# Eight-core two-layer transformer kernel: dummy matmuls between the steps taken out, two sequences interleaved anew

## The diff under test

All of `WARM_STEPS` goes; the 11 dummies ahead of the first step stay. The order of the lanes is new on all four compute engines. On TensorE the last step of block B, `rest` (the second down product for tiles 2 and 3, 16 matmuls with line 393), is split in two: `rest0` (three of the four slices) comes ahead of `down3`, `rest1` after `count`. The last output part of lane 1 is stored as two single tiles. The centring of `browc`, one row, moves from `centre2` to `centre1` on ScalarE.

```diff
-WARM_STEPS = {("turn", A, 0): 2, ("gturn", A, 0): 3, ("x2turn", A, 0): 2, ("hturn", A, 0): 3,
-              ("up0", A, 0): 1, ("turn", A, 1): 3, ("qk", A, 1): 1, ("carry", A, 1): 1,
-              ("hturn", A, 1): 1, ("turn", B, 0): 2, ("gturn", B, 0): 2, ("up0", B, 0): 5,
-              ("up0", B, 1): 1}
+WARM_STEPS = {}
 STEPS = {
     "tensor": (
...
-               "up0 up1 row down0 up2 up3 down1 down2 down3 count rest"),
+               "up0 up1 row down0 up2 up3 down1 down2 rest0 down3 count rest1"),
...
 TURNS_TAKEN = {
-    "tensor": ("00100010100100100011001110100110110000000100100010100101111101011110101010001111"
-               "1011011100000001010000111111111111"),
-    "vector": "0010100110010000011001001111001010110110010011001001110001111010101111",
-    "scalar": "00010100001011011101001000010010010011010110111011011110010000100011111111",
-    "gpsimd": "001010100101110000111001011001001111",
+    "tensor": ("01000100110000100010011110100110110000000100100010100101100011111111100110001111"
+               "100111110000000101000100111111111111"),
+    "vector": "0101000110010000011000101111010010101011010011000011011001111011011011",
+    "scalar": "00101000001011011110001000010010010101010100111111011110010000100101111111",
+    "gpsimd": "010010100011110000111001011001001111",
 }
...
+            for b, count, j in ((0, 1, slice(0, 2)), (0, 2, slice(2, 4)), (1, 1, slice(0, 2)), (1, 2, slice(2, 3)), (1, 3, slice(3, 4))):
+                wait(sp, "out", b, count)
+                sp.dma_start(out[b].rearrange("p (j n) -> p j n", j=NT)[:, j], yout[b][:, j]).then_inc(s["store", b], 16)
             for b in range(LANES):
-                for half in range(2):
-                    j = slice(half * NT // 2, (half + 1) * NT // 2)
-                    wait(sp, "out", b, half + 1)
-                    sp.dma_start(out[b].rearrange("p (j n) -> p j n", j=NT)[:, j], yout[b][:, j]) \
-                        .then_inc(s["store", b], 16)
-            for b in range(LANES):
-                wait(sp, "store", b, 32)
+                wait(sp, "store", b, 32 + 16 * b)
...
                 elif step == "centre1" and b == 0:
                     act.wait_ge(s["w_ffn"], 1)
                     nc.scalar.activation(w_ffn2[:], w_ffn[:], ACT.Copy, scale=ROOT_P).then_inc(s["cent_ffn"], 1)
+                    act.wait_ge(s["mid_in"], 32)
+                    centre(browc[:], brow[:], "cent_mod", parts=1)
...
                 elif step == "centre2" and b == 0:
                     act.wait_ge(s["mid_in"], 32)
-                    centre(browc[:], brow[:], "cent_mod", parts=1)
                     for f in range(NF):
                         centre(w2_c[:, f, :], w2_s[:, f, :], "cent_mod")
...
-                            if j % 2:
+                            if j % 2 or b == 1 and j == 2:
                                 ins.then_inc(s["out", b], 1)
```

## What the kernel has to compute

```python
x = x + 0.5 * ffn0(ln(x))      # one 128x128 weight (int4-rounded) + bias + low rank part
x = x + attn0(ln(x))           # retention, 8 heads of 16, group norm, silu gate, output weight
x = x + 0.5 * ffn0(ln(x))
x = x + 0.5 * mod(ln(x))       # block A ends here
x = x + attn1(ln(x))           # chunked retention, 4 heads, key 32, value 64, rms norm, gate
x = x + 0.5 * mod(ln(x))       # block B ends here
# mod(h): scores = h @ w_router; the better half of the 512 tokens get
#         h + sigmoid(score) * (gelu(h @ W1 + b1) @ W2 + b2); the others pass through
```

## Baseline

| | before |
|---|---|
| median of 3 runs | 121.87 us (121.5 to 128.59) |
| profiled execution: time, span of its slowest core | 121.69 us, 119.9 us |
| spans of the 8 cores | 118.5 to 119.9 us |
| PE, DVE, ACT, POOL busy | 111.4, 83.4, 72.6, 49.4 us |
| chain that ended last, by engine | PE 75%, DVE 8%, ACT 7%, issue 5%, DMA 3% |
| dummies (line 403), both kinds | x38, 14.0 us of records, 474 ns mean |
| mean granted TensorE clock of the core shown | 0.983 |
| store of an output part, 128 KB, issue to landing | 1.7 us |

### Its profile

How to read it: one execution, slowest core, us unless ns; L and a number is a source line. 1 busy time by engine, 2 the same in 40 slices (tenths; PEclk the granted TensorE clock), 3 DMA queues, 4 the chain that set the end, 5 groups by cost and what they waited for, 6 DMA issues and landing times.

```text
span 119.9 us, 4221 instructions; the slowest of 8 cores (118.5 to 119.9 us)
## 1 busy us (share of the span) xinstructions
PE 111.4 (93%) x1715; PEld 88.0 (73%) x1715; DVE 83.4 (70%) x261; ACT 72.6 (61%) x245; POOL 49.4 (41%) x93
## 2 busy tenths in 40 slices
PE   5899999979789999999999999999969999999990
PEld 1358888867657785599987699898558866996690
DVE  6667998992496348977599509698568785775632
ACT  4046859927996673994939690609733392929500
POOL 5033372497088974002595002574624573060000
PEclk9999999999967999999999999999999999999998
DMA  3899998000000000000000000000000000002002
GB/s 81 178 240 382 263 305 314 27 5 5 5 0 8 0 5 0 0 5 0 0 0 0 11 0 0 5 5 0 0 0 5 5 0 0 5 0 87 0 3 87
DMA packets 2501, 6.12 MB, mean 51 GB/s; under 512 B 289, under 2 KB 1202, under 8 KB 2354
## 3 DMA queue, kind: packets, MB, share of 16 engines
q1 hardware_dynamic: 2450, 5.84, 16.5%
q10 hardware_dynamic: 32, 0.02, 0.1%
HBM read 5.33 MB, written 0.52 MB: 49 GB/s over the span
## 4 chain that ended last, share of the span: by engine, by line
PE 75%; DVE 8%; ACT 7%; issue 5%; DMA 3%; DVEq 0%; ACTq 0%
PE ps L393 12%; PE ps L380 9%; PE ps L274 7%; PE ps L403 6%; PE ps L265 5%; PE ps L373 3%; PE ps L559 3%; PE ps L531 3%; PE ps L284 3%; PE ps L326 3%; PE ps L349 3%; DMA lead<-in_lead 3%; PE ps L257 2%; PE ps L443 2%; DVE work L1013 2%
## 5 line engine op out<-in xcount | busy, mean ns | idle before, releaser
L403 PE MATMUL ps<-ones_b 128*128 128x512 bf16 x38 | 14.0, 474 | 1.3 <-POOL ones_b L858 1.3
L663 ACT ACTIVATE sq<-x 128x129 f32<-128x129 f32 x32 | 9.6, 308 | 4.9 <-DVE x L994 4.8
L844 POOL TENSOR_TENSOR rstd<-ve,mhalf 128x2 f32<-128x2 f32 x12 | 8.3, 704 | 9.0 <-ACT sq L663 8.9
L810 ACT ACTIVATE work<-ps,mid 128x512 f32<-128x512 f32 x16 | 10.6, 693 | 2.2 <-PE ps L380 1.4
L380 PE MATMUL ps<-xt,mid 128*128 128x512 f32 x24 | 11.8, 593 | 0.0
L853 POOL TENSOR_TENSOR um<-um 128x96 f32<-128x96 f32 (+1 forms) x4 | 2.0, 488 | 20.2 <-DVE um L1084 12.4
L626 ACT COPY xt<-ps 128x256 f32<-128x256 f32 x12 | 4.0, 379 | 9.1 <-PE ps L265 9.1
L1186 DVE SCALAR_TENSOR_TENSOR above<-ps,own,mid 128x512 bf16<-128x512 f32 (+3 forms) x16 | 7.8, 545 | 1.5 <-PE ps L573 1.5
L1013 DVE TENSOR_TENSOR work<-ps,masks 128x1024 f32<-128x1024 f32 (+1 forms) x8 | 7.3, 948 | 2.1 <-PE ps L326 2.1
L393 PE MATMUL ps<-w_c,work 128*128 128x129 f32 x64 | 8.6, 277 | 0.0
L393 PE MATMUL ps<-mid,work 128*128 128x128 f32 x64 | 8.6, 278 | 0.0
(11 more groups left out here) (202 smaller groups left out, 292.4 us busy)
## 6 DMA issues: line engine op xcount, KB each, us to landing
rot<-in_rot SPq DMA_DIRECT2D x2, 512.0 KB, 9.0
rot<-in_rot SPq DMA_DIRECT2D x1, 1024.0 KB, 14.5
mid<-in_mid SPq DMA_DIRECT2D x1, 834.0 KB
late<-in_late SPq DMA_DIRECT2D x1, 512.5 KB, 12.3
xin<-in_x SPq DMA_DIRECT2D x2, 256.0 KB, 5.1
xtin<-in_xt SPq DMA_DIRECT2D x2, 256.0 KB, 6.2
out_x<-xin SPq DMA_DIRECT2D x4, 128.0 KB, 1.7
w_qkvg<-in_wqkvg SPq DMA_DIRECT2D x1, 256.0 KB, 6.0
```

The costliest lines, as they stand in the source:

```text
L403: nc.tensor.matmul(bank(b, k), ones_b[:, 0:P], ones_b[:], start=True, stop=True)
L663: ins = nc.scalar.activation(sq[b][:, j * W:(j + 1) * W], src[b][:, j, 0:W], ACT.Square, accum_out=dst[b][:, j:j + 1])
L810: nc.scalar.activation(hid[b][:, f, :], bank(b, 2 - f % 2), ACT.Gelu_apprx_tanh, bias=b1_s[:, f:f + 1]).then_inc(s["act", b], 1)
L844: nc.gpsimd.tensor_tensor(rstd[b][:, at], ve[b][:, at], mhalf[:, at], ALU.pow).then_inc(s["rstd", b], 1)
```

## A guess before measuring

From about 30 us on, TensorE's program order was taken to bound the kernel. 121.9 - 2.4 (dummies) - 0.1 (end) + 0.5 (clock) = 119.9 us, 8 times in 10 between 117.2 and 122.6.

## Measured

Run time went up by 1.5%.

| | before | after |
|---|---|---|
| median | 121.54 us (121.3 to 128.59, 6 runs) | 123.47 us (122.53 to 124.25, 6 runs) |
| ratio, 95% interval | | 1.015 [1.0108, 1.0193] |
| profiled execution: time, span of its slowest core | 121.69, 119.9 us | 124.25, 122.5 us |

The change makes the kernel 1.5% slower. The page of the kernel after, on its slowest core: span, busy times, TensorE's granted clock in 40 slices (tenths of full speed), and the chain by engine.

A forecast was written before the change was run, and what follows sets the result against it.

The forecast's parts named there:

- The chain share of the dummies: Dummies between TensorE's steps: 4.9 us of the chain that ended last, of which 2.4 us are gained.
- Five dummies as a plain wait of 1 us: Between a turn and the first up product: five dummies, 1.08 us; about 1 us becomes a wait for ScalarE's copy.
- The new interleaving fills half: Between TensorE's steps: half of the dummies' 4.9 us stays as waits that the new order of lanes doesn't fill.
- The clock charge of 0.5 us: TensorE's low clock at 34 to 37 us may last longer with fewer matmuls between the gaps: 0.5 us charged.
- The way to the other side: Low clock in two or three more stretches, about 1.5 us each, and freed waits unfilled: about 124.5 us.
- The end as a gain of 0.1 us: At the kernel's end: the last store is half as large but keeps nearly all its 1.7 us; perhaps 0.1 us gained.
- The bias row costs nothing: The new place of the bias row costs nothing that the chain shows.

## Review

### Why the prediction was wrong

Forecast were 119.9 us (117.2 to 122.6) from 121.9, a gain of 1.6%; measured were 123.47 from 121.54, a loss of 1.5% [1.0108, 1.0193].

**The main cause.** The dummies between the steps stood in real waits of TensorE, so there was next to nothing to gain by taking them out, and with them out the half clock (1.2 for 2.4 GHz) fell on products that set the pace. Taken out alone, with the order and the end untouched, they made the kernel 2.9 us slower (124.20 for 121.34 us). With 12 of the 27 kept, those between 34 and 46 us and at 88 us, it took 121.56 us, as before. In the trace without dummies the half clock lasted 3.4 us at about 46 us on five of eight cores and at about 90 us on four; one such stretch cost 1.1 to 1.5 us, and a core with several ended at 122.8 us beside one at 118.7. With the twelve, no core of the trace had either. The kernel after took 123.47 us, 0.7 less than without the dummies alone, though single runs of the two overlap (122.53 to 124.25 and 123.35 to 124.69 us).

**What the loss is made of.** The span of the slowest core rose by 2.15 us (119.5 to 121.65, medians of the executions). 0.85 of it is the clock: the slowest core lies 1.25 us above the median of the cores at full clock, where it was 0.4 us before. The other 1.3 is on cores at the full clock too (120.4 for 119.1). Their traces say where: the new order of the lanes loses 1.0 us in block B, since TensorE waits 1.4 us for VectorE's mask of lane 1's scores, which lane 0's product with the output weight used to cover; the new end loses 1.0 us behind the last matmul and gains 0.5 us ahead of it (19.9 for 20.4 us from lane 0's first up product of block B to the last matmul); and the part up to the first up product of block A gains about 0.5 us (45.5 for 46.1 us). That adds up to 1.0 of the 1.3 us; the rest stays open. No run put only the order in block B back, so its 1.0 us is read from the traces and not tested. With the first steps alone back in the old order the time stayed at 123.40 us.

**The chain share of the dummies: read correctly, valued wrongly.** 4.9 us of the chain that ended last were dummies between steps. The prediction took half of that, 2.4 us, as gained. *This is the step that failed.* In the old order the gain was 0.1 to 0.4 us: the two cores of the kernel without dummies that were spared the costly stretches ended at 118.7 us, and the medians of the kernel before are 118.8 us (cores with the one free stretch) and 119.1 us (cores with none). The chain names the instruction ahead of a step on its own engine, and a dummy is always there; it doesn't say when the step's input was ready. The chain of the kernel before, ahead of the first up product of block A:

```profile
45.00 0.65 PE ps L403 x3
45.65 0.22 PE ps L265 x2
```

reads as three dummies and then the turn. But VectorE wrote the `h` that is turned only from 44.90 us on, and its second half from 45.56 us. With the dummies gone the chain at the same place reads GpSimd's roots 1.37 us, VectorE's `h` 0.30 us, and then the turn.

**Five dummies as a plain wait of 1 us: right.** The kernel with twelve dummies kept lacks these five, and its time didn't move. In its trace and in that of the kernel after, TensorE waits 1.0 us there for ScalarE's copy of what was turned.

**"The new interleaving fills half": partly right.** With the dummies put back into the new order the kernel took 124.5 us, 0.9 more than without, so the new order does put work where some of them stood, ahead of the first up product of block A. But on the cores at the full clock the kernel after is not faster than the one before: 120.4 us for 119.1.

**The clock charge of 0.5 us: mis-sized, and for another place.** The sum charged 0.5 us for a low stretch at 34 us that lasts longer; the clock took 0.85 us, in the trace by stretches at 46 and 93 us and, on one core, at 25 and 35 us. The way to the other side had named the mechanism, with 1.5 us for a stretch, near the 1.1 to 1.5 us measured, and gave 124.5 us for two or three of them; in the trace of the kernel after three cores had one, and a fourth had two, which together held up its first up product by 1.6 us. The chance of 0.51 for a change within 2% covers the measured loss of 1.5%, but nothing in the sum leads to a loss. Two things were overlooked. The low stretch before lay at 34 us, where it cost nothing; at 46 and 90 us none came in the traces of the old order with dummies (all 27, or the twelve). And the metric is the slowest of eight cores: it is enough that one has a costly stretch. In the kernel after 14 of 48 core records lie under a mean clock of 0.99.

**The end as a gain of 0.1 us: wrong in sign.** The cores lose 1.0 us there: VectorE's last tile comes 1.07 instead of 0.65 us behind the last matmul, since the selection counts now come behind most of the last product and hold up all four tiles; and the span ends 2.77 instead of 2.19 us behind that tile (medians). Of this the split store is 0.35 us, by the trace with the store in one; the whole of that kernel took 123.31 us, no clear gain. A store of half the size doesn't land sooner; on the slowest core after (KB each, median us from issue to landing):

```profile
out_x<-xin SPq DMA_DIRECT2D x3, 128.0 KB, 1.8
...
out_x<-xin SPq DMA_DIRECT2D x2, 64.0 KB, 1.9
```

By the Trainium skill, "DMA: Bandwidth & Descriptors", section "Anatomy of one DMA — SWDGE (gpsimd) path", the fixed part of about 2.0 us, mostly the receipt of the write, doesn't scale with size; it says so of the path through GpSimd. These rows, of the Sync queue, agree that the size hardly matters, with 1.8 us for 128 KB and 1.9 for 64 KB, both a little under that figure. Against the loss of 1.0 us stands the gain of 0.5 us ahead of the last matmul, and the split of the last product is needed in this order: with the whole end as before the kernel took 123.94 us.

**The bias row costs nothing: not tested by itself.** No wait for it stands in the chain of after.

### What to carry to other kernels

Filler work on the chain of an engine is worth only the distance to the next wait behind it: before counting it as a gain, ask when the input of the step behind it was ready, and look at the clock of the products that follow. Filler can be thinned where it guards nothing (15 of 27 were free to go here), and is worth keeping ahead of dense products that follow a stretch of small matmuls and waits. When steps are put in a new order, look at what each product used to cover: one moved ahead of the scores whose masking it had covered opened a wait of 1.4 us. A store cut in two to shorten the end has a fixed latency and a serial issue, and whatever is moved behind the last product must not hold up the output.

### What the runs showed of the hardware

- The half clock came without any long idle time. In the slowest core of the kernel after it came at 46.2 us, and the longest wait of TensorE in the ten microseconds ahead was 0.7 us. The longest in the whole kernel was 1.4 us (VectorE's mask, at 93 us). From the waits of that core (in total us, times, longest us):

```profile
PE ps L358 <- DVE work L1008: 1.4, 1, 1.4
...
PE ps L553 <- ACT xt L620: 1.0, 1, 1.0
```

The Trainium skill, "TensorE: Matmul & The Clock Gate", section "A second HAM failure mode: psum-queue depth-cycling", describes a kernel whose matmul groups are parted by short idle times often enough that the clock swings between its two levels. The trace agrees in part: on core 1 of the kernel without dummies TensorE was busy 1.37 of 3 us from 87 us on, and then the granted clock was 0.65 and 0.78:

```profile
87.00:90.00 3.00, 1.37 (x69) 1.05 (x67) 2.82 (x7) 0.84 (x3) 0.37 (x1) 1.00 0.00 0
90.00:93.00 3.00, 2.85 (x74) 2.53 (x74) 1.52 (x3) 1.17 (x2) 1.82 (x4) 0.65 0.02 5
93.00:96.00 3.00, 2.94 (x71) 2.68 (x72) 1.59 (x6) 1.19 (x7) 0.71 (x1) 0.78 0.00 0
```

But core 2 of the same execution ran the same steps three microseconds sooner with the same 1.37 of 3 us, and kept the full clock:

```profile
84.00:87.00 3.00, 1.37 (x69) 1.11 (x68) 2.68 (x7) 0.98 (x3) 0.52 (x1) 1.00 0.00 0
87.00:90.00 3.00, 2.85 (x81) 2.49 (x80) 1.80 (x4) 1.17 (x2) 1.83 (x4) 1.00 0.02 5
```

What decides between the two no run here shows.

- Cores with the same program differ: in one execution of the kernel after two of the eight had three or four microseconds at the half clock at 46 us, one at 93 us, one at 25 and at 35 us, and four none but the one behind their last matmul. The mean clock of a core hides this: it took the place of the stretch to tell a free one from a costly one.
- Three stores within 1.1 to 1.7 us on one queue, in after: the first took 0.33 us to issue, the second 0.65 to 1.31 us over the eight cores, the last 0.43 us.
